# Denominators by fours on three banks, and a new spread of the maxima over the steps, in a two-attention kernel

## What was changed

The sums for the denominators are made over four steps in place of two: three additions on GpSimd, in two buffers, then one group of four matmuls by ones. This group is a job (`dn`) that takes a bank in turn like any other, and ScalarE copies its result out; two results of a group are added by VectorE before the reciprocal. Bank M2, which the denominators held through A, joins the two others there, so jobs rotate over three banks except in four steps of B. The 384 maxima of a batch are one stream: five in each step of A (four in four of its steps), three in twelve steps of B and three or four in the other 52. The jobs of the register rows move two steps later in B. The order of the two row halves in the score matmuls of B follows the maximum before them. The instructions of SyncE's queue are laid out by steps, not by groups. The matmuls of A's scores read only the query rows that are filled by then.

```diff
-RS_AT, RT_AT, RV_AT, RX_AT = 3, 9, 12, 17
-PAIRS = STEPS_A // 2
+RS_AT, RT_AT, RV_AT, RX_AT = 5, 11, 14, 19
+PO_B, PO_A = (45, 47, 53, 55), (13, 14, 15, 16)
+QUADS = STEPS_A // 4
...
+def unit_slots():
+
+    few = {RS_AT, RS_AT + 1, RT_AT, RT_AT + 1, *range(RV_AT, RV_AT + NC // 2), *PO_B}
+    counts_a = [4 if k in PO_A else 5 for k in range(STEPS_A)]
+    rest = (GROUPS * 4 * NC - sum(counts_a) - 3 * len(few), STEPS_B - len(few))
+    counts_b, i = [], 0
+    for k in range(STEPS_B):
+        counts_b.append(3 if k in few else (i + 1) * rest[0] // rest[1] - i * rest[0] // rest[1])
+        i += k not in few
+    order = [("a", 2), ("a", 3)] + [("b", g) for g in range(GB)] + [("a", 0), ("a", 1)]
+    stream = [u for kind, g in order for u in max_units(kind, g)]
+    units, ends, at = [], [[] for _ in range(STEPS)], 0
+    for k, n in enumerate(counts_a + counts_b):
+        units.append(stream[at:at + n])
+        for i in range(at, at + n):
+            if i % (4 * NC) == 4 * NC - 1:
+                kind, g = order[i // (4 * NC)]
+                ends[(k + 1) % STEPS].append(("fa", kind, g))
+        at += n
+    assert at == len(stream)
+    return units, ends
+
+
+UNITS, FA = unit_slots()
+
+
+def lay(step, units, fa, sizes, behind):
+
+    i, n = sizes[0], sizes[0] + sizes[1]
+    step[0] += units[:i]
+    step[1] += units[i:n]
+    step[2] = fa + (units[n:] + step[2] if behind else step[2] + units[n:])

...
+    for k in range(STEPS_B):
+        units = [u for u in UNITS[STEPS_A + k] if more or u[0] == "mb"]
+        fa = [j for j in FA[STEPS_A + k] if more or j[1] == "b"]
+        registers = RV_AT <= k < RV_AT + NC // 2
+        sizes = (2, 0) if registers or (units and units[0][0] == "ma") else (2, 1)
+        lay(s[k], units, fa, sizes, registers)
...
+    for i in range(QUADS - 1):
+        s[4 * i + 7][3].append(("dn", i))
...
+    for k in range(STEPS_A):
+        units = [u for u in UNITS[k] if not first or u[0] == "mb"]
+        fa = [j for j in FA[k] if not first or j[1] == "b"]
+        sizes = (2, 1) if units and units[0][0] == "ma" else (2, 0) if k in PO_A else (3, 0)
+        lay(s[k], units, fa, sizes, False)
     return s


...
+def halves_order(slots):
+
+    out = []
+    for step in slots:
+        pair, last = [], 1
+        for part in step[0:2]:
+            last = part[-1][5] if part and part[-1][0] == "mb" else last
+            pair.append((1 - last, last))
+        out.append(pair)
+    return out
+
+
+def banks(slots):

     out = []
     for k, step in enumerate(slots):
-        of = 3 if three is not None and k >= three and not RV_AT <= k < RV_AT + NC // 2 else 2
+        of = 2 if len(slots) == STEPS_B and RV_AT <= k < RV_AT + NC // 2 else 3
         out += [(j, of) for part in step for j in part if j[0] != "rv" or j[1] == 0]
     return out

...
         def b_steps(b, last):
             n = b + 1
-            for g in range(GB):
-                if g + 1 < GB:
-                    shift(b, "b", g + 1, b_spot(b, last, ("fa", "b", g + 1)))
-                elif not last:
-                    shift(n, "a", 0, b_spot(b, last, ("fa", "a", 0)))
-                if g:
-                    dens(b, "b", g - 1)
-                else:
+            for k in range(STEPS_B):
+                for _, kind, g in FA[STEPS_A + k]:
+                    if kind == "b":
+                        shift(b, "b", g, b_spot(b, last, ("fa", "b", g)))
+                    elif not last:
+                        shift(n, "a", g, b_spot(b, last, ("fa", "a", g)))
+                if k >= NC and k % NC == 1:
+                    dens(b, "b", k // NC - 1)
+                if k == 2:
+                    load_residual(b, 0)
+                if k == 4:
                     dens(b, "a", GA - 1)
-                if g == 0:
-                    load_residual(b, 0)
+                if k == 7:
+                    recs(b, "a", GA - 1)
                 if not last:
...
+        def add_four(n, i, t):
+
+            k, done = 4 * i + t, n * (3 * QUADS) + 3 * i
+            four = SUM[:, i % 2]
+            if t == 1:
+                if n or i >= 2:
+                    spot = dn_spot(n, i - 2) if i >= 2 else dn_spot(n - 1, QUADS - 2 + i)
+                    wait_apart(pool, m_full[spot.bank], spot.upto())
+            else:
+                wait_apart(pool, summed, done + t - 1)
             wait_apart(pool, e_done, n * (2 * STEPS) + (2 * k + 2))
-            nc.gpsimd.tensor_tensor(SUM[:, :, :], probs(k - 1), probs(k), ALU.add).then_inc(summed, 1)
+            nc.gpsimd.tensor_tensor(four, probs(k - 1) if t == 1 else four, probs(k), ALU.add).then_inc(summed, 1)

...
+                if i % 2 == 0:
+                    if i >= 4:
+                        scale(n, "a", i // 2 - 2)
                     elif before:
-                        scale(b, "b", GB - 2 + g)
-                if before and i == 1:
-                    residual(b, 1)
...
+        def take_dens(n, i):
+
+            spot, at = dn_spot(n, i), n * GROUPS + i // 2
+            if i % 2 == 0 and (n or i):
+                last = at - 1 if i else (n - 1) * GROUPS + (GA - 1)
+                act.wait_ge(den_out, last * 16 + 16)
+            act.wait_ge(m_full[spot.bank], spot.upto())
+            nc.scalar.activation(DEN[:, i % 2, :], M4[spot.bank][:, :], ACT.Copy).then_inc(m_free[spot.bank], 1)
...
+                i = j[1]
+                pe.wait_ge(summed, n * (3 * QUADS) + (3 * i + 3))
+                for jj in range(4):
+                    done = mm(m[32 * jj:32 * jj + 32, :], ones32[:, :], SUM[:, i % 2, jj, :], start=True, stop=True,
+                              skip_group_check=True)
             elif kind == "po":
                 if j[1] == 0:
                     pe.wait_ge(reg_fix, n + 1)
...
+            rows_a = A_MAX_ROWS + 8 * (q + 1)
             if c == 0 and pair == 0:
                 if kind == "a":
-                    pe.wait_ge(sha_in, max(GA, n * GA + (g + 1)) * 16)
+                    pe.wait_ge(sha_in, (n * GA + (g + 1)) * 16)
                 else:
                     pe.wait_ge(shb_in, n * (GB * 32) + (g + 1) * 32)
             if not (n == 0 and step == 0):
                 pe.wait_ge(e_done, n * (2 * STEPS) + (2 * step + pair - 1))
-            for e in ((0, 1) if kind == "a" or pair == 0 else (1, 0)):
+            for e in order:
                 to = Sg[pair][:, e * HALF:(e + 1) * HALF]
                 if kind == "a":
-                    last = mm(to, KA[0:A_ROWS, 4 * q + 2 * pair + e, ks], QA[0:A_ROWS, qs], start=True, stop=True)
+                    last = mm(to, KA[0:rows_a, 4 * q + 2 * pair + e, ks], QA[0:rows_a, qs], start=True, stop=True)
                 else:
                     rows = slice(64 * e, 64 * e + B_ROWS)
...
+            if kind == "a":
+                own.link(v.tensor_tensor(of, of, RC[:, g % 2, 1, :], ALU.add))
+                own.settle()
+            v.reciprocal(of, of).then_inc(rc_done, 1)
```

More of the change, by code:

```diff
@@ L107, in pass_jobs @@
     return out
[L110 to L129, removed]
-        else:
-            step[2] += [u0, u1]
-            step[3] += [u2, u3]
+def unit_slots():
[24 more added lines that the diff above has]
+    step[2] = fa + (units[n:] + step[2] if behind else step[2] + units[n:])
 def jobs_b(more):
     s = [[[] for _ in range(PARTS)] for _ in range(STEPS_B)]
-    for g in range(GB):
-        if g + 1 < GB:
-            s[g * NC + 1][2].append(("fa", "b", g + 1))
-        elif more:
-            s[g * NC + 1][2].append(("fa", "a", 0))
+    s[3][3].append(("dn", QUADS - 1))
     for hf in range(2):
@@ L148, in jobs_b @@
         s[RV_AT + c // 2][2].append(("rv", c))
-    for c, at in enumerate((45, 47, 53, 55)):
+    for c, at in enumerate(PO_B):
         s[at][2].append(("po", c))
[L151 to L155, removed]
+    for k in range(STEPS_B):
[4 more added lines that the diff above has]
+        lay(s[k], units, fa, sizes, registers)
     return s
@@ L580, in shift @@
             wait_apart(sp, sh_out, at * 16 + 16)
+            if kind == "a" and n * GA + g:
+                wait_apart(sp, sha_in, (n * GA + g) * 16)
+            elif kind == "b" and n * GB + g:
+                wait_apart(sp, shb_in, (n * GB + g) * 32)
             if kind == "a":
@@ L597, in dens @@
             if kind == "a":
-                wait_apart(sp, dn_free, n * GA + (g + 1))
-                src = RB[0:P:32, slot, :]
+                for i in (2 * g, 2 * g + 1):
+                    spot = dn_spot(n, i)
+                    wait_apart(sp, m_free[spot.bank], spot.upto())
+                sp.dma_start(den_d[slot].rearrange("w h s -> h w s"), DEN[0:P:32, :, :]).then_inc(den_out, 16)
+                wait_apart(sp, den_out, at * 16 + 16)
+                sp.dma_start(RC[:, slot, :, :], den_d[slot].rearrange("w h (r c) -> (h r) w c", c=16)
+                             ).then_inc(rc_in, 16)
             else:
@@ L708, in a_steps @@
         def a_steps(n, b, before):
[L709 to L721, removed]
```

(61 more changed lines are left out.)

149 lines of the change are left out of this document (55 added, 94 removed).

## The computation

```python
x = L0_attn_h_t                      # (8, 1024, 256)
xn = _layernorm(x)
# attention A: 8 heads of 128 + 32, from latents of 32
q = concat(c_q @ W_UQ + b_UQ, c_q @ W_QR + b_QR); k = concat(c_kv @ W_UK + b_UK, k_r)
a = softmax(q @ k.T / sqrt(160)); out_a = (a @ v_c) @ W_O + b_O
# attention B: 16 heads of 16; a cosine with a global query, rescaled and compared
# with 0.9, puts each key into one of two sets; a row uses the keys of its own set,
# and the first 5 rows (registers) take the mean over both sets
logits = (q * D ** -0.5) @ k.T
tok_out = where(pos, softmax(logits | pos) @ v, softmax(logits | ~pos) @ v)
out_b = concat(reg_out, tok_out) @ W_proj + b_proj
x = x + out_a + out_b
```

## The kernel as it stood

| what | us |
|---|---|
| time, median of 3 runs (lowest to highest) | 3112.72 (3109.84 to 3118.35) |
| the profiled execution, its own time | 3124.31 |
| its span | 3122.5 |
| TensorE busy | 2950.3 (94%) |
| VectorE busy | 2243.7 (72%) |
| ScalarE busy | 1738.0 (56%) |
| GpSimd busy | 896.3 (29%) |
| mean granted TensorE clock | 0.977 |
| maxima, VectorE (3037 reductions in the record) | 1940.2 |
| denominator matmuls (1024 instructions) | 135.1 |
| additions for them, GpSimd (128) | 292.8 and 292.5 |

### Its profile

The page is one execution under the profiler, slowest core; times in us unless marked ns, Lnnn a source line. Parts: engine busy times, 40 slices in busy tenths (PEclk is TensorE's granted clock), DMA queues, the critical chain, the costliest instruction groups (busy, mean ns, idle before and its releaser), DMA issues.

```text
span 3122.5 us, 45726 instructions
## 1 busy us (share of the span) xinstructions
PE 2950.3 (94%) x17346; PEld 1304.0 (42%) x17346; DVE 2243.7 (72%) x4016; ACT 1738.0 (56%) x2047; POOL 896.3 (29%) x359
## 2 busy tenths in 40 slices
PE   7899989999999999999999999999999999999997
PEld 5555533334433344344433443344333443344333
DVE  5566625798669866887678767986688767876791
ACT  2333345665457645665566555764566556654574
POOL 3322226102530054004500252016400450035201
PEclk9999989999999999999999999999999999999998
DMA  5755354225011420234021501152023402160001
GB/s 195 229 204 186 136 162 73 56 47 109 19 35 47 80 61 23 62 59 85 20 65 37 107 20 45 37 90 57 20 61 56 86 19 68 35 109 17 20 14 36
DMA packets 128411, 225.01 MB, mean 72 GB/s; under 512 B 48546, under 2 KB 79170, under 8 KB 126000
## 3 DMA queue, kind: packets, MB, share of 16 engines
q1 hardware_dynamic: 128192, 222.10, 29.4%
HBM read 143.44 MB, written 78.32 MB: 71 GB/s over the span
## 4 chain that ended last, share of the span: by engine, by line
PE 71%; DVE 22%; issue 2%; ACT 2%; DMA 2%; POOL 1%; SPq 1%; POOLq 0%; ACTq 0%; DVEq 0%
PE O L1209 22%; DVE mx L1502 18%; PE M L1128 14%; PE M L1122 8%; PE S L1188 5%; PE S L1191 4%; PE M L1225 4%; PE M L1080 3%; PE M L1168 2%; PE M L1170 2%; PE M L1141 1%; PE M L1098 1%; ACT PT L975 1%; PE M L1094 1%; POOL SUM L846 1%
## 5 line engine op out<-in xcount | busy, mean ns | idle before, releaser
L1502 DVE TENSOR_REDUCE mx<-M 128x1 f32<-128x512 f32 x3037 | 1940.2, 684 | 535.3 <-PE M L1128 334.7
L975 ACT ACTIVATE PTx<-S 128x1024 f32<-128x1024 f32 x768 | 746.3, 1022 | 504.1 <-PE S L1191 289.0
L975 ACT ACTIVATE PT<-S 128x1024 f32<-128x1024 f32 x768 | 748.0, 1022 | 472.2 <-PE S L1191 240.4
L1128 PE MATMUL M<-KB,QB 50*128 50x512 f32 x2048 | 726.3, 487 | 73.0 <-DVE mx L1502 44.3
L1128 PEld LDWEIGHTS M<-KB,QB 50*128 50x128 f32 x2048 | 295.8, 186 | 780.2 <-DVE mx L1502 571.6
L1191 PE MATMUL S<-QB,KB 52*128 52x512 f32 x2048 | 454.1, 417 | 2.5 <-ACT PT L975 1.6
L1122 PE MATMUL M<-KA,QA 98*128 98x512 f32 x989 | 414.2, 460 | 15.7 <-DVE mx L1502 10.0
L846 POOL TENSOR_TENSOR SUM<-PT 128x2048 f32<-128x2048 f32 x64 | 292.8, 4574 | 397.7 <-PE M L1225 184.0
L846 POOL TENSOR_TENSOR SUM<-PTx 128x2048 f32<-128x2048 f32 x64 | 292.5, 4570 | 177.2 <-PE M L1225 177.2
L1188 PE MATMUL S<-QA,KA 114*128 114x512 f32 x1024 | 318.8, 415 | 3.8 <-DMA QA<-sh_d 3.4
L1122 PEld LDWEIGHTS M<-KA,QA 98*128 98x128 f32 x989 | 168.3, 188 | 308.4 <-issue 179.3
(11 more groups left out here) (199 smaller groups left out, 1887.4 us busy)
## 6 DMA issues: line engine op xcount, KB each, us to landing
KA<-kt_d SPq DMA_DIRECT2D x48, 512.0 KB, 7.1
QB<-qk_d SPq DMA_DIRECT2D x192, 128.0 KB
KB<-qk_d SPq DMA_DIRECT2D x192, 128.0 KB
qk_d<-QB SPq DMA_DIRECT2D x16, 1024.0 KB, 4.1
kt_d<-QB SPq DMA_DIRECT2D x16, 1024.0 KB, 4.3
RB<-recb_d SPq DMA_DIRECT2D x64, 256.0 KB
vb_d<-VB SPq DMA_DIRECT2D x8, 1536.0 KB, 5.5
VB<-vb_d SPq DMA_DIRECT2D x8, 1536.0 KB, 12.7
```

Source lines behind the costliest of these rows:

```text
L975: nc.scalar.activation(probs(k)[:, 2 * pair:2 * pair + 2, :], Sg[pair][:, :].rearrange("p (j s) -> p j s", j=2), ACT.Exp, scale=SCALE_A if ...
L1128: done = mm(m[:, :], QB[rows, 2 * q + a, at:at + P], KB[rows, 2 * q + a, keys], start=True, stop=True)
L1502: v.tensor_reduce(mx[:, g % 2, unit, kh:kh + 1], m[:, :], AX.X, ALU.max).then_inc(free, 1)
```

## Measured

The kernel now needs 3.5% less time.

The changed kernel takes 3004.53 us (median of 4 runs, 2996.68 to 3006.84) against 3112.8 us: a ratio of 0.9646, with a 95% interval of 0.9623 to 0.9668. The profiled execution's own time is 3003.64 us, its span 3001.9 us against 3122.5 us, its mean granted clock 0.972 against 0.977.

What follows compares the result with a forecast made beforehand. The prediction took VectorE to bound B and TensorE to bound A. Eight batches at -13 us and +12 us once gave about -90 us, 3022 us; it predicted 3025 us, range 2975 to 3090.

Steps and rivals of the forecast that it cites:

- the third bank: Early steps of B, the loop's second part: the third bank may save 1 or 2 us more a batch.
- B is bound by VectorE: B's 64 steps a batch: VectorE's maxima set the pace; fewer a step save 11 to 13 us a batch.
- A is bound by TensorE: A's 32 steps a batch: 8.3 us less denominator matmuls, 7.8 us more for 28 maxima; A stays as it is.
- The first batch's A: First batch's A: 13 steps without maxima become bound by GpSimd, more maxima follow; 10 to 14 us more, once.
- The rival: Every A: GpSimd's additions delay the exponentials by 15 us, B's TensorE floor is 2.7 us; 3160 us; chance of slower 0.11.

## Looking back

### Why the prediction was right

The forecast was 3025 us in a range of 2975 to 3090, and 3004.5 us was measured. The direction and most of the size were right, but the account behind them was only half right, and that the sum came out was in part luck. The largest part of the gain came with something that the forecast had put at 1 or 2 us a batch: the third bank that the denominators set free, with the new places of jobs and loads that came along.

In steps, by medians: making the sums over four steps alone took the kernel from 3115 to 3098 us (-17). Adding the third bank, with the new places of jobs and loads but still four maxima a step, gave 2993 us (-105). Five maxima in A and three or four in B gave 2962 us once a load was moved out of the way (-31). With that load where the change put it, the kernel takes 3004.5 us (+42). The -105 us are of many edits together. Of them, 14.6 us a batch (7.0 in A, 7.6 in B), two pieces are shown to be the bank's alone: 3.0 us a batch in B, whose first steps grew by that much when they had two banks again, and 0.34 us in each of six plain steps of A, 2.1 us. The rest lies in the new places, the clock and perhaps more of the bank, and was not separated.

- **B is bound by VectorE, so fewer maxima make it shorter; 11 to 13 us a batch.** Right in direction and size: with the load moved, B took 189.6 us against 200.9 with four maxima everywhere, 11.3 us. Plain steps of B take 2.70 us with four maxima and 2.12 with three. The reading behind it was a little off. The forecast took a step for four times a maximum's recorded 0.68 us; but maxima overlap in the record, four take 2.48 us of the 2.70, and VectorE waits 0.22 us for a matmul. One maximum fewer is worth 0.58 us. In the change itself, 4.8 of the 11.3 were lost again to a load (below).
- **The third bank saves 1 or 2 us a batch, in B's early steps.** This is the term that was mis-sized. With four maxima everywhere, B took 200.9 us against 207.2 before; 3.0 of these 6.3 us went away when steps 0 to 2 had two banks again. In A, which the forecast left out, fours alone gave 123.2 us and fours with three banks and the new places 116.2. With A's jobs, denominators and maxima, on two shared banks and all else new, the kernel took 3270 us, 278 more: a denominator's bank is held until ScalarE has copied it out, TensorE's wait for VectorE's maxima grew from 29 to 112 us, and 365 us in place of 92 ran at 1.2 GHz. The kernel before never shared two banks like this, so the 278 us are a warning and not the size of the gain.
- **A is bound by TensorE, so 8.3 us of matmuls less and 7.8 us of maxima more leave it as it is.** The first term measured 6.5 us (129.7 to 123.2), since the matmuls overlap with their neighbours. The second, 28 maxima at 0.28 us (a price for which the forecast named no row), measured 9.8 us (116.2 to 126.0): 6.8 are the maxima, 0.24 us each, since A takes 123.0 us once a small addition of VectorE is made short (below), and 3.0 are that addition. That A was at TensorE's floor before was wrong: with four maxima a plain step takes 3.07 or 3.21 us now and took 3.41 or 3.44, though TensorE showed no gap in either. A TensorE that the record shows as busy can still have matmuls that wait for a bank. The errors nearly cancelled, with 7.0 us of the bank and the new places unforeseen: A came out 3.7 us shorter.
- **Not foreseen: the clock.** In B's steps 0 to 15 the kernel before spent 68 us of the run at 1.2 GHz and the changed one none, worth at most 4 us a batch (an estimate from half the clock); in the second half of A it went from 7 to 61 us.
- **Not foreseen: a load that stops TensorE.** Loads of KA came to lie beside the third and fourth of the four steps with 64 small matmuls for the register rows. The next transfer of instructions came behind them, TensorE stood for 2 to 3 us in step 17 of B, and its clock fell to 1.2 GHz after it. Moving this load by six steps, and the next by two, gave 42 us. That TensorE lacked its instructions is argued from the order of the transfers.
- **Not foreseen: the addition of two results.** It has two SBUF inputs and waited for GpSimd's running addition, 2668 ns in the median where 161 ns is possible. Written as a reduction of one input, at 178 ns, it gave another 31 us.
- **The first batch's A, 10 to 14 us longer.** It was 6.3 us longer (121.5 to 127.8).
- **The rival, GpSimd's chain holding up A by 15 us with B at its floor of 2.7 us.** Neither came. GpSimd's queue is nearly full in A (additions of 4.57 us with 0.27 us between them), but ScalarE waited for it for only 24 us in the whole run, and plain steps of B with three maxima take 2.12 us.

So the right total came from 12.7 us in B, by 11.3 + 6.3 - 4.8, where 12 to 15 were forecast, and 3.7 in A, by 6.5 + 7.0 - 6.8 - 3.0, where none were.

### What to carry to other kernels

Where two engines hand banks to each other, count the banks before calling either of them the bound: here plain steps of A fell from 3.41 to 3.07 us with a third one, though TensorE had shown no gap. Give a buffer that a busy in-order engine empties its own bank or one in three; one in two cost 278 us here. Price one more instruction by what it adds to a step (0.58 us) and not by its recorded length (0.68). Watch where large loads fall when steps with many short instructions move, and give VectorE no operation with two SBUF inputs while GpSimd works on SBUF if a one-input form exists.

### What the runs showed of the hardware

- TensorE can stop for lack of something that the profile doesn't name: 2.15 us of `issue` inside a group of eight matmuls, up to 1.3 us after a 16 KB transfer of instructions that had come behind 1.5 MB of loads had landed. In six such stops TensorE went on 1.3 to 1.6 us after the landing. Steps of 64 small matmuls ran without a stop when no such load lay beside them, and in the kernel before also with the load beside the first two.
- A 128x16 addition with two SBUF inputs took 161 ns with no addition of GpSimd running and up to 3786 ns under one, always ending 0.03 to 0.04 us after it; a reduction of one 128x32 input in its place took 176 to 186 ns.
- Reductions of 128x512 from PSUM on VectorE are recorded at 0.68 us each, but start 0.60 us apart where none has to wait for its matmul.
- Recorded waits can be a small part of a loss: with two banks in A they grew by 88 us and the time by 278, with TensorE's granted clock at 0.944 in place of 0.985.
